# The causal mask of diagonal attention blocks: a product on TensorE in place of a selection on GpSimd

## The edit

A constant `masked_b` of 128x128 in bf16 is made at the start: zero where the query is at or after the key, and -1e30 elsewhere. After the two score products of a half, a diagonal block adds this constant to the first 128 columns of both heads, as a product with the unit matrix into the same PSUM accumulation. The selection on GpSimd and its semaphore are gone, and the value product waits for the exponentials alone.

```diff
-CONSTS = 24
+CONSTS = 26
+MASKED = -1.0e30
...
+        masked_b = sb("masked_b", [P, P], BF16)
...
-            for t in (v_sb, sel_b, pads, shift_rows):
+            for t in (v_sb, sel_b, pads, shift_rows, masked_b):
                 nc.gpsimd.memset(t[:], 0.0).then_inc(consts, 1)
...
+            nc.gpsimd.affine_select(out=masked_b[:], in_=masked_b[:], compare_op=ALU.is_ge, fill=MASKED, base=0,
+                                    pattern=[[1, P]], channel_multiplier=-1).then_inc(consts, 1)
...
-            def mask(g, u):
+            def blocks_weighed(g, u):
 
                 pool.wait_ge(exp_done, NSB + 2 * NU * g + 2 * (u + 1))
-                pool.sem_inc(pool_passed, 1)
-                c0 = first_col(u)
-                t = prob[:, u % NPB, :, c0:c0 + P]
-                nc.gpsimd.affine_select(out=t, in_=t, compare_op=ALU.is_ge, fill=0.0, base=0,
-                                        pattern=[[0, HPG], [1, P]], channel_multiplier=-1).then_inc(mask_done, 1)
...
-                    if on_diagonal(u):
-                        mask(g, u)
+                    if (g, u) in SPLIT_AT:
+                        blocks_weighed(g, u)
                     for _ in range(SPLIT_AT.get((g, u), 0)):
                         split_piece(n)
...
+                if j == NC - 1:
+                    pool.wait_ge(s_ready, 2 * NU * NKV)
...
-                if on_diagonal(u):
-                    mask(NKV - 1, u)
...
                         ins = M(ps[:, 2 * (n % NSB) + h, c0:CH], qk[rows, par, PAIRS, kt * P:(kt + 1) * P],
-                                qk[rows, par, hf, j * CH + c0:(j + 1) * CH], start=True, stop=True,
-                                tile_position=(SLOT * h, 0))
+                                qk[rows, par, hf, j * CH + c0:(j + 1) * CH], start=True, stop=not on_diagonal(u),
+                                skip_group_check=True, tile_position=(SLOT * h, 0))
+                    if on_diagonal(u):
+                        for h in range(2):
+                            ins = M(ps[:, 2 * (n % NSB) + h, c0:c0 + P], ident_b[:], masked_b[:], start=False, stop=True,
+                                    skip_group_check=True)
                     ins.then_inc(s_ready, 1)
...
-                if on_diagonal(u):
-                    pe.wait_ge(mask_done, len(diagonal) * g + diagonal.index(u) + 1)
-                else:
-                    pe.wait_ge(exp_done, NSB + 2 * NU * g + 2 * (u + 1))
+                pe.wait_ge(exp_done, NSB + 2 * NU * g + 2 * (u + 1))
```

More of the change, by code:

```diff
@@ L326, in build @@
         exp_done = sem("exp_done")
-        mask_done = sem("mask_done")
         pv_done = sem("pv_done")
@@ L594, in _ @@
                 nc.gpsimd.memset(t[:], 1.0).then_inc(consts, 1)
-            for t in (v_sb, sel_b, pads, shift_rows):
+            for t in (v_sb, sel_b, pads, shift_rows, masked_b):
                 nc.gpsimd.memset(t[:], 0.0).then_inc(consts, 1)
-            pool.wait_ge(consts, 10)
+            pool.wait_ge(consts, 11)
             nc.gpsimd.memset(v_sb[:, :, HD:HD + 1], 1.0).then_inc(consts, 1)
@@ L606, in _ @@
                                     pattern=[[1, P]], channel_multiplier=-1).then_inc(consts, 1)
-            numbered = 16
+            nc.gpsimd.affine_select(out=masked_b[:], in_=masked_b[:], compare_op=ALU.is_ge, fill=MASKED, base=0,
+                                    pattern=[[1, P]], channel_multiplier=-1).then_inc(consts, 1)
+            numbered = 18
             nc.gpsimd.iota(pad_ids[:, :, 0], pattern=[[P, PADS]], base=2 * T, channel_multiplier=1).then_inc(consts, 1)
@@ L1620, in scores @@
                         ins = M(ps[:, 2 * (n % NSB) + h, c0:CH], qk[rows, par, PAIRS, kt * P:(kt + 1) * P],
-                                qk[rows, par, hf, j * CH + c0:(j + 1) * CH], start=True, stop=True,
-                                tile_position=(SLOT * h, 0))
+                                qk[rows, par, hf, j * CH + c0:(j + 1) * CH], start=True, stop=not on_diagonal(u),
[4 more added lines that the diff above has]
+                                    skip_group_check=True)
                     ins.then_inc(s_ready, 1)
-            diagonal = [u for u in range(NU) if on_diagonal(u)]
             def times_values(g, u):
```

## The computation

```python
scores = jnp.einsum('bqhgd,bkhd->bhgqk', qg, k) * scale
causal = jnp.tril(jnp.ones((seqlen, seqlen), dtype=bool))
scores = jnp.where(causal, scores, -jnp.inf)
attn = jax.nn.softmax(scores, axis=-1)
y = jnp.einsum('bhgqk,bkhd->bqhgd', attn, v)
```

## Where the time went without the edit

| what | us |
|---|---|
| median of three runs | 519.78 |
| span of the profiled execution | 525.6 |
| TensorE matmuls busy | 461.9 (88%) |
| ScalarE busy | 352.7 (67%) |
| GpSimd busy | 185.6 (35%) |
| exponentials, L823, busy | 259.2 (x320) |
| ScalarE idle before L823, of that until scores L1620 | 37.5, 31.5 |
| score products, L1620, busy | 118.8 (x640) |
| value products, L1640, busy | 151.7 (x1280) |
| selection on GpSimd, L664, busy | 46.5 (x64) |
| from 110 to 190 us: TensorE, ScalarE busy in 80 us | 77.33, 72.84 |
| from 270 to 350 us: TensorE, ScalarE busy in 80 us | 74.36, 57.96 |

### Profiler output for the unedited kernel

One profiled execution on the slowest core, in us unless ns is written; L12 is line 12 of the kernel. 1 busy time (PEld: TensorE's weight loads), 2 busy tenths in 40 slices (PEclk: granted clock), 3 DMA queues, 4 the chain that ended last, 5 costly groups with the idle time before them and its releaser, 6 DMA issues.

```text
span 525.6 us, 9844 instructions
## 1 busy us (share of the span) xinstructions
PE 461.9 (88%) x3202; PEld 261.0 (50%) x3202; DVE 312.2 (59%) x859; ACT 352.7 (67%) x548; POOL 185.6 (35%) x243
## 2 busy tenths in 40 slices
PE   1496999999999999999999997997797899999981
PEld 1484333233323333333334442466685799998871
DVE  6977336733395313743157676587976466666646
ACT  3246889998998989989987775754151355555520
POOL 3632012016678033671212034017065044444410
PEclk9969799999999999999999998999798799999996
DMA  7131105443892539623359703056125333444268
GB/s 205 32 80 46 27 19 162 119 98 102 198 341 65 116 93 304 199 78 82 100 152 360 297 22 101 2 125 178 39 82 161 82 111 113 124 128 124 82 217 293
DMA packets 61243, 69.09 MB, mean 131 GB/s; under 512 B 12259, under 2 KB 53443, under 8 KB 60579
## 3 DMA queue, kind: packets, MB, share of 16 engines
q1 hardware_dynamic: 57371, 58.21, 39.0%
q0 software_dynamic: 3408, 9.34, 5.0%
q10 hardware_dynamic: 416, 0.92, 0.7%
HBM read 32.68 MB, written 26.22 MB: 112 GB/s over the span
## 4 chain that ended last, share of the span: by engine, by line
PE 57%; DVE 15%; ACT 10%; issue 7%; DMA 3%; POOL 2%; SPq 2%; another core or an unknown queue 1%; ACTq 0%; DVEq 0%; POOLq 0%
PE ps L1640 17%; PE ps L1620 11%; ACT prob L823 10%; PE ps L1824 8%; PE ps L1843 4%; PE ps L1766 3%; PE ps L1676 2%; PE ps L1560 2%; PE ps L1847 2%; PE ps L1815 2%; PE ps L1833 2%; PE ps L1581 2%; DVE y_sb L1503 1%; DVE stats L1222 1%; PE ps L1649 1%
## 5 line engine op out<-in xcount | busy, mean ns | idle before, releaser
L823 ACT ACTIVATE prob<-ps 128x1024 f32<-128x1024 f32 (+3 forms) x320 | 259.2, 921 | 37.5 <-PE ps L1620 31.5
L1640 PE MATMUL ps<-prob,v_sb 128*32 128x512 f32 (+3 forms) x1280 | 151.7, 547 | 2.0 <-POOL prob L664 2.0
L1620 PE MATMUL ps<-qk 64*128 64x512 f32 (+3 forms) x640 | 118.8, 433 | 15.0 <-ACT prob L823 11.1
L664 POOL TENSOR_SCALAR_AFFINE_SELECT prob<-prob 128x512 f32<-128x512 f32 x64 | 46.5, 731 | 182.1 <-ACT prob L823 182.0
L1620 PEld LDWEIGHTS ps<-qk 64*128 64x128 f32 x640 | 52.7, 186 | 110.0 <-ACT prob L823 92.6
L759 POOL DMA_INDIRECT pair_out<-yo,xg x39 | 37.4, 959 | 59.0 <-DVE yo L1483 58.7
L1640 PEld LDWEIGHTS ps<-prob,v_sb 128*32 128x32 f32 x1280 | 25.3, 108 | 46.1 <-issue 32.1
L717 POOL DMA_INDIRECT rows_by_expert<-xs,slots x32 | 31.4, 981 | 26.4 <-ACT xs L838 9.2
L1134 DVE COPY o_sb<-ps 128x512 f32<-128x512 f32 x16 | 11.1, 691 | 47.7 <-PE ps L1640 47.7
L1766 PE MATMUL ps<-x2T,ws 128*128 128x512 f32 (+1 forms) x144 | 36.4, 402 | 0.0
L1824 PE MATMUL ps<-w,xt_hi 128*128 x156 | 33.0, 334 | 0.0
(11 more groups left out here) (199 smaller groups left out, 695.5 us busy)
## 6 DMA issues: line engine op xcount, KB each, us to landing
qk<-qT SPq DMA_DIRECT2D x138, 64.0 KB, 2.1
w_parts<-parts SPq DMA_DIRECT2D x16, 352.0 KB
w<-w_parts SPq DMA_DIRECT2D x2, 2816.0 KB, 14.4
xg<-rows_by_expert SPq DMA_DIRECT2D x39, 129.0 KB
yfin<-pair_out SPq DMA_DIRECT2D x8, 512.0 KB, 8.1
raw<-in_w SPq DMA_DIRECT2D x8, 352.0 KB
w_parts_d<-parts SPq DMA_DIRECT2D x16, 176.0 KB
w_parts<-w_parts_d SPq DMA_DIRECT2D x1, 2816.0 KB
```

The lines of the kernel that those rows point to most:

```text
L664: nc.gpsimd.affine_select(out=t, in_=t, compare_op=ALU.is_ge, fill=0.0, base=0, pattern=[[0, HPG], [1, P]], channel_multiplier=-1).then_in ...
L823: nc.scalar.activation(prob[:, u % NPB, 2 * hf:2 * hf + 2, c0:CH], ps[:, b:b + 2, c0:CH], ACT.Exp, scale=SCALE).then_inc(exp_done, 1)
L1620: ins = M(ps[:, 2 * (n % NSB) + h, c0:CH], qk[rows, par, PAIRS, kt * P:(kt + 1) * P], qk[rows, par, hf, j * CH + c0:(j + 1) * CH], start=T ...
L1640: ins = M(ps[VW * h:VW * (h + 1), O_BANK, c0:CH], v_sb[:, kt, :], prob[:, u % NPB, h, c0:CH], start=(kt == 0), stop=(u == LAST_OF[j]), ski ...
```

## A guess before measuring

TensorE was taken to bound the diagonal blocks, pacing with ScalarE elsewhere. Added products 20.5 us, less 5.1 hidden, less 4.5 of selection waits, gave 10.9, put at 10 us more: 529.8 us, range 521 to 537 us.

## Measured

The kernel now needs 5.8% more time.

The changed kernel takes 550.24 us (549.69 to 551.02, four runs) against 520.29 us (519.34 to 521.77, four runs) for the kernel before: a ratio of 1.0579, 95% interval 1.0544 to 1.0614. It is 30 us slower, three times the 10 us forecast. The profiled execution before, with a span of 525.6 us, lies above all timed runs of that kernel, and that of after, with a span of 547.9 us, is the shortest run of its own (549.69 us); so spans are not subtracted here. For the experiments the kernel before was timed again, 14 times, with a median of 518.84 us, and their ratios are to those runs. The ratios with their intervals are estimated from the single runs and differ from the quotients of the medians by up to 0.2%. The kernel with the added products on 64 rows had, beside four fast runs, one slow run of 836.68 us, which its median and its ratio leave out.

A forecast was written before the change was run, and what follows sets the result against it.

The forecast's parts named there:

- the 10 us forecast: Whole kernel: added time of 10.9 us, put at 10 us because the hidden share was uncertain, giving 529.8 us.
- its three terms: Diagonal blocks: 20.5 us gross for added products, less 5.1 us hidden, less 4.5 us of ended waits for GpSimd's selection.
- What bounds the stage: Diagonal blocks: TensorE is the later engine, as 31.5 us of ScalarE's idle time ends on the score products.
- The price of the added products, 0.32 us a block: 64 diagonal blocks: four added products cost as much as four bf16 transposes, 0.32 us, so 20.5 us of TensorE.
- What is hidden, 5.1 us: First two blocks of each of 16 diagonal runs: ScalarE still paces, hiding 0.16 us of each, 5.1 us.
- What the selection's end gives back, 4.5 us: GpSimd's selection: TensorE waited for it 4.5 us in nine places, where weight splitting held GpSimd up; this goes away.
- The sum: Whole kernel: 15.4 us left on the path less 4.5 us of waits, 10.9 us more, put at 10 us.
- Its rival: Diagonal blocks: short products overlap the 64-row score products, costing almost nothing; 4.5 us of waits go, 515.3 us; faster 0.08.

## Looking back

### Why the prediction was wrong

It had the direction and the bound right, and the sizes of its three terms wrong, one of them by far.

The main cause of the 30 us: each diagonal block got two pairs of products on all 128 rows of the array, one behind each half of its scores, and the score products use 64 rows. In the block of 128 columns of one diagonal run (four such blocks in a row) that costs TensorE 0.59 us (0.36 to 0.95 us), and TensorE is what this stage waits for. With the added products left out the kernel took 517.14 us against 518.84 before; with the same number of products of the same columns on the 64 rows of the scores, which leaves half of the triangle unmasked, 524.40 us; with all four products on 128 rows in one burst for each block, 534.89 us; as the change has them, in two pairs, 550.24 us (520.29 before, beside it).

**What bounds the stage: right.** The prediction read from 31.5 us of waits of the exponentials for scores that TensorE is late on diagonal blocks. After the change these waits are 57.5 us, and TensorE is busy for 98% of the time from 110 to 270 us. The reading was too broad in one thing: of the 31.5 us, 22.4 stand before exponentials of full width, and only 9.2 before the narrower ones, which lie on the diagonal alone; it is these that went to 32.3 us.

**The price of the added products, 0.32 us a block: this step failed.** It was read from four bf16 transposes in one burst, 20.5 us for 64 blocks. The figure holds for a burst: put into one, the products cost 0.32 us in the block of 128 columns, and that kernel is 17 us over the one without a mask (1.0309 - 0.9976 = 3.3%). But the diff puts two products behind each half. Two pairs cost 2 x 0.22 = 0.44 us by the starts, and the scores of a 128-column block went from 0.36 to 0.51 us since the halves stand apart. Together that is 0.59 us more. The four blocks of the diagonal run that was read in the traces, of 512, 384, 256 and 128 columns, cost 0.63, 0.60, 0.50 and 0.59 us more. Averaged over all 16 runs, these blocks took 1.31, 1.18, 1.07 and 0.95 us from the scores to the work behind them, against 0.77, 0.64, 0.63 and 0.38 in the kernel without a mask, some of whose blocks are drawn out as well (those of 256 columns took from 0.43 to 1.02 us). That is 2.1 us a run and some 34 us for the kernel in place of 20.5. The transposes stand between values and scores and add one change of the array's shape there; the added products make three in each block. The prediction did not ask what that would do to their neighbours.

The Trainium skill's page "TensorEngine Tiling (Array Packing)", section "Key Properties", says that a change of the tiling mode, not of the tile alone, drains TensorE. The trace agrees as far as it can be seen: the next scores start 0.04 us after the pair on 64 rows, which keeps the mode, and 0.22 us after the pair on 128 rows, which changes it. Whether it is a drain, or weight loads that can't go ahead while all rows are in use, or only that the two products on 64 rows run together, none of these runs tells apart. What is shown is that the place and the rows of the products make the price.

**What is hidden, 5.1 us: too much.** The blocks cost some 34 us more on TensorE, and the time rose by 31 us over the kernel without a mask, so 2 to 3 us were hidden. The prediction had them in the first two blocks of every run, 0.16 us in each; in the run that was read nothing is hidden, as from its first scores to its last value products all 2.3 us arrive. Where the rest is hidden was not traced.

**What the selection's end gives back, 4.5 us: too much.** With the selection gone and nothing in its place the ratio of 0.9976 (0.9951 to 1.0001) gives 1.2 us, at most 2.5 and perhaps nothing. The 4.5 us were idle time of TensorE's weight loads, in nine places; its products stood idle for the selection in four of them, for 2.0 us. Nor was it weight splitting that held GpSimd up at the two longest of these (0.74 and 0.70 us). One of them, in the timeline of the kernel before:

```profile
155.73 5.53 POOL L664 TENSOR_SCALAR_AFFINE_SELECT prob<-prob 128x512 f32<-128x512 f32 x4 [0.69 <-ACT prob L823]
157.40 1.07 PE L1640 MATMUL ps<-prob,v_sb 128*32 128x512 f32 x8 [0.70 <-POOL prob L664]
```

GpSimd had been idle for 0.69 us before it (for 4.51 us at the other), until the exponentials came, and its four selections there took 1.21 to 1.62 us each, against a median of 0.635 us. Why they were slow is open. The 46.5 us of GpSimd's busy time were off the path, as forecast.

**The sum.** Forecast: 20.5 - 5.1 - 4.5 = 10.9, put at 10 us. Measured: 34, less 2 to 3, less 1, some 30 us. All three misses point the same way, and the first is the largest, some 13 us of 19. With nothing hidden the prediction's own sum comes to 535.8 us, so its upper bound of 537 us left 1 us for the price of a product, the one figure taken from another place in the kernel. Its rival, that the short products overlap the scores and cost almost nothing, was nearer the truth for products on 64 rows (some 6 us over no mask) than for those of the change (31 us).

### What to carry to other kernels

A short product on TensorE is priced with its neighbours: read the start of the work before to the start of the work after at a place with the same alternation of shapes, not the pitch inside a burst. Here small products of all rows, put between products of half the rows, made both dearer. Collected in one burst they cost 17 us in place of 31, with the same result; on the rows and at the tile position of their neighbours 6 us, but such a product adds only half of the keys, and a whole mask of that kind was not tried. None of them was faster than the selection on GpSimd. Work moved off an engine that is not the bottleneck gains only the waits that it caused, and of these the idle time of the products counts (2.0 us), not that of the weight loads (4.5 us).

### What the runs showed of the hardware

At a granted clock of 1.00, between score products of 128 columns on 64 rows: a pair of bf16 products of 128x128 on all rows held the next score products off by 0.22 us, and one of the same columns on the scores' own 64 rows by 0.04 us. With 32 columns the full-row pair still took 0.15 us. Four full-row products in one burst took 0.32 us. The four score products took 0.36 us side by side and 0.51 us in two pairs with full-row products between.
